# A four-layer graph network on one core: where a node's last edge is found, which operands build the one-hots, and how long the edge slots are

### What does this kernel compute?

```python
edge_index = jnp.stack([src, dst])
# layer 0: agg = 0; agg[src] += edge_attr_64; agg[dst] += edge_attr_64; then an MLP on [x, agg]
# layer 1: mean of edge_attr_16 over the edges of each dst; then an MLP on [x, mean, u]
# layer 2: sum over the edges of each dst of  x[src] @ weight[edge_type]
# layer 3: an edge MLP on [x[src], x[dst], edge_attr_32]; mean and max over each dst; a node MLP
x = _layernorm(x + layer(x))          # after each of the four
```

### What was edited?

1. The histogram of `dst` (196 of 388 batches of one-hots) is gone. `dst` is sorted, so it is viewed as 640 rows of 625. Early in sort B, 640 sampled values are counted with one-hots and TensorE, which gives, for each of 98 x 128 nodes, the row where its last edge lies. GpSimd fetches these rows (98 gathers of 128 rows of 2500 bytes, a ring of 7 buffers), and ScalarE counts in each row the elements below the limit (Sign with an accumulated output). 50 rows are counted ahead of the first turn of sort B, 48 between the turns after it; 58 rows are fetched ahead of the first scatter, 8 more in each of five scatter groups.
2. The one-hots of `src` compare int32 digits with a table of counts that lies in PSUM, where before bf16 digits were compared with a bf16 table in SBUF; one batch for each slot in 48 chunks, where before there were 7 or 8 for a chunk of four slots in 52 chunks.
3. ScalarE, not SyncE, issues the loads in layers 0 and 1 and in stage 3.
4. Slots of 25 steps (was 5) in stage 2, the last one worked off in parts of 5, and of 16 steps (was 8) in stage 3.
5. In these loops the step semaphore is cleared at each turn (`fresh`), where before a wait counted from a register.

```diff
-SL = 5
-NS = 5
+SL2 = 25
+NS2 = 5
+PART2 = 5
-SL3 = 8
+SL3 = 16
 NS3 = 4
...
+    def fresh(self):
+        self.wait(self.n)
+        self.eng.sem_clear(self.sem)
+        self.base = self.n = 0
...
-        HIST = ((C1, C1 + 28, 7, 0), (C1 + 28, C1 + 36, 8, 1), (C1 + 36, C1 + 52, 8, 2))
+        HIST = ((C1, C1 + CB // (HB * HPER), 1), (C1 + CB // (HB * HPER), C1 + (CB + CA) // (HB * HPER), 2))
...
-                h = hot[:, i % 2]
-                v.tensor_tensor(h[:, 0:NB], count_hi[:, :, :], over(digits[:, d, at], 1, NB), ALU.is_equal)
-                v.tensor_tensor(h[:, NB:], count_lo[:, :, :], over(digits[:, d + 1, at], 1, P),
+                h = hot[:, i % 2]
+                v.tensor_tensor(h[:, :, 0:NB], over(k.ps[:, 6, 0:NB], 1, HB), over(digits[:, 0, at], 2, NB), ALU.is_equal)
+                v.tensor_tensor(h[:, :, NB:], over(k.ps[:, 6, 0:P], 1, HB), over(digits[:, 1, at], 2, P),
                                 ALU.is_equal).then_inc(hot_ready, 1)
...
+            def fetch_row(i):
+                if i >= RING:
+                    pool.wait_ge(fined, i - RING + 1)
+                gather(pool, ring[i % RING], ins["dst"].rearrange("(r c) -> r c", c=SC), row_i[:, i:i + 1], row_got[i % RING])
+
+            pool.wait_ge(rows_ready, 1)
+            for i in range(ROWS_AT):
+                fetch_row(i)
             pool.wait_ge(tabs_zero, 16 * ZQ * NTAB)
             for g, n in enumerate(LEFTS):
                 pool.wait_ge(sums_ready, g + 1)
                 pool.wait_ge(row_ready, g + 1)
                 for t in range(n):
                     i = left_at[g] + t
+                    if g < (NB - ROWS_AT) // FINE_TURN:
+                        for r in range(t * FINE_TURN // n, (t + 1) * FINE_TURN // n):
+                            fetch_row(ROWS_AT + g * FINE_TURN + r)
...
+            def fine(i):
+                act.wait_ge(row_got[i % RING], 16 * (i // RING + 1))
+                if i >= 2:
+                    act.wait_ge(fined, i - 1)
+                act.activation(junk[:, i % 2, :], ring[i % RING], ACT.Sign, scale=-1.0, bias=limit[:, i:i + 1],
+                               accum_out=found[:, i:i + 1]).then_inc(fined, 1)
...
+            for i in range(FINE_AT):
+                fine(i)
+            at = FINE_AT
             for e in range(2 * LGP):
                 sortB.fetch(act, e)
                 if e % 2 == 0:
                     keep_sums(e // 2)
+                elif at < NB:
+                    for i in range(at, at + FINE_TURN):
+                        fine(i)
+                    at += FINE_TURN
```

More of the change, by code:

```diff
@@ L35 @@
 HB = 16
+HPER = 4
 ZQ = 8
-DG = -(-T // HB) * HB
-CONSTS = 16
+SR, SC = 640, 625
+RING = 7
+FINE_AT = 50
+FINE_TURN = 8
+ROWS_AT = 58
+CONSTS = 18
 PER_SLOT = 4.3
@@ L43 @@
 CH = SL * NS
-CHUNKS = T // CH
-SL3 = 8
+SL2 = 25
+NS2 = 5
+CH2 = SL2 * NS2
+CHUNKS2 = T // CH2
+PART2 = 5
+SL3 = 16
 NS3 = 4
@@ L232, in edges_01 @@
         sameB, sameA = sb("sameB", [P, CB], BF16), sb("sameA", [P, CA], BF16)
-        digits = sb("digits", [P, 4, DG], BF16)
-        count_hi, count_lo = sb("count_hi", [P, NB, HB], BF16), sb("count_lo", [P, P, HB], BF16)
-        hot = sb("hot", [P, 2, NB + P, HB], BF16)
+        digits = sb("digits", [P, 2, CB + CA], I32)
+        count = sb("count", [P, P], I32)
+        hot = sb("hot", [P, 2, HB, NB + P], BF16)
+        some5, digit5 = sb("some5", [P, SR // P], I32), sb("digit5", [P, 2, SR // P], I32)
+        cum5 = sb("cum5", [NB, P])
+        row_f, row_i = sb("row_f", [P, NB]), sb("row_i", [P, NB], I32)
+        limit_i, limit, found = sb("limit_i", [P, NB], I32), sb("limit", [P, NB]), sb("found", [P, NB])
         v64, v16 = sb("v64", [P, NQ, SG, D]), sb("v16", [P, NQ, SG, A16])
@@ L264, in edges_01 @@
         lv16 = dflat[:, LEFT * D:LEFT * R1W].rearrange("p (t f) -> p t f", f=A16)
-        hflat = hot[:, :, :, :].rearrange("p a b t -> p (a b t)").bitcast(F32)
+        hotf = hot[:, :, :, :].rearrange("p a t b -> p (a t b)")
+        hflat = hotf.bitcast(F32)
         mates = hflat[:, 0:2 * SG * P].rearrange("p (a t i) -> p a t i", a=2, t=SG)
-        lo_i = hflat[:, 0:P * HB].bitcast(I32)
-        hi_i = hflat[:, P * HB:(P + NB) * HB].bitcast(I32)
+        hot5 = hotf[:, 4 * SG * P:4 * SG * P + (SR // P) * (NB + P)].rearrange("p (t b) -> p t b", b=NB + P)
+        ring = [run80[:, :, :, :].rearrange("p q t f -> p (q t f)")[:, r * SC:(r + 1) * SC].bitcast(I32) for r in range(4)] + \
+               [runS[:, :, :, :].rearrange("p q t f -> p (q t f)")[:, r * SC:(r + 1) * SC].bitcast(I32) for r in range(3)]
         ends_i = hflat[0:NB, 0:4 * P].bitcast(I32).rearrange("h (a l) -> h a l", a=4)
@@ L325, in sort_B, with sample_digits, sample_rows @@
                         sortB.compare(v, s, i)
+                        if i == 1:
+                            sample_digits()
+                        if i == 7:
+                            sample_rows()
                         if i == LEFT_AT:
                             left_prepare()
+            def sample_digits():
+                v.wait_ge(l_some, 16)
+                v.wait_ge(consts, 4)
+                s.done(v.tensor_scalar(digit5[:, 0], some5[:, :], 7, None, ALU.logical_shift_right))
+                s.link(v.tensor_scalar(digit5[:, 1], some5[:, :], P - 1, None, ALU.bitwise_and))
+                v.tensor_tensor(hot5[:, :, 0:NB], over(count[:, 0:NB], 1, SR // P), over(digit5[:, 0], 2, NB),
+                                ALU.is_equal).then_inc(hot5_ready, 1)
+                v.tensor_tensor(hot5[:, :, NB:], over(count[:, :], 1, SR // P), over(digit5[:, 1], 2, P),
+                                ALU.is_ge).then_inc(hot5_ready, 1)
+                v.tensor_scalar(limit[:, :], limit_i[:, :], 0.5, None, ALU.add).then_inc(limit_ready, 1)
+            def sample_rows():
+                v.wait_ge(counted5, 1)
+                s.link(v.tensor_scalar(row_f[:, :], k.ps[:, 3, 0:NB], -1.0, 0.0, ALU.add, ALU.max))
+                v.tensor_copy(row_i[:, :], row_f[:, :]).then_inc(rows_ready, 1)
             def left_prepare():
@@ L401, in _ @@
             bounds(0, dst_i, T, k.same, same_ready, 0)
+            v.wait_ge(fined, NB)
             s.done(v.memset(run80[:, NQ - 1, SG - 1, :], 0.0))
@@ L496, in chores @@
                 v.wait_ge(summed, len(LEFTS))
[L497 to L505, removed]
+                v.wait_ge(sums_ready, len(LEFTS))
+                s.done(v.tensor_copy(k.ps[:, 6, 0:P], count[:, :]))
+                s.done(v.tensor_scalar(digits[:, 0], k.src_i[:, LEFT:T], 7, None, ALU.logical_shift_right))
+                yield 3.4, None
+                s.done(v.tensor_scalar(digits[:, 1], k.src_i[:, LEFT:T], P - 1, None, ALU.bitwise_and))
+                yield 3.4, None
                 s.link(v.memset(k.same[:, T:], 0.0))
@@ L509, in chores @@
                 yield 3.4, None
-                v.wait_ge(digits_done, 4)
-                length(0, dst_i[:, :], T, digits_i[0])
-                yield 3.4, None
+                s.done(v.tensor_scalar(found[:, :], found[:, :], 0.5, SC / 2, ALU.mult, ALU.add))
+                length(0, dst_i[:, :], T, Xf[:, 0:T].bitcast(I32))
+                v.scalar_tensor_tensor(out=found[:, :], in0=row_f[:, :], scalar=float(SC), in1=found[:, :], op0=ALU.mult,
+                                       op1=ALU.add).then_inc(ends_found, 1)
+                yield 3.8, None
                 v.memset(k.X[96:P, LASTN:NB, :], 0.0).then_inc(x_clear, 1)
@@ L530, in _, with batch @@
             s.link(v.tensor_copy(k.tails[1][:, :], runS[:, NQ - 1, SG - 1, :]))
-            def batch(c, a, per, i, first, columns):
-                n = first + per * (c - a) + i
-                if not (isinstance(c, int) and first == 0 and c == a and i < 2):
+            def batch(c, a, i, first):
+                n = first + HPER * (c - a) + i
+                if first or not is_first(c - a) or i >= 2:
                     v.wait_ge(counted, n if i == 0 else n - 1)
-                at = bass.ds(columns + HB * (per * (c - a) + i), HB)
-                d = 2 if first else 0
+                at = bass.ds(HB * n, HB)
@@ L538, in batch, with body @@
                 h = hot[:, i % 2]
-                v.tensor_tensor(h[:, 0:NB], count_hi[:, :, :], over(digits[:, d, at], 1, NB), ALU.is_equal)
-                v.tensor_tensor(h[:, NB:], count_lo[:, :, :], over(digits[:, d + 1, at], 1, P),
+                v.tensor_tensor(h[:, :, 0:NB], over(k.ps[:, 6, 0:NB], 1, HB), over(digits[:, 0, at], 2, NB), ALU.is_equal)
+                v.tensor_tensor(h[:, :, NB:], over(k.ps[:, 6, 0:P], 1, HB), over(digits[:, 1, at], 2, P),
                                 ALU.is_equal).then_inc(hot_ready, 1)
-            def body(c, a, per, first, columns, base):
-                s.turn(base + PER * (c - a))
+            def body(c, a, first):
@@ L545, in body @@
                 for q in range(NQ):
                     slot(c, q)
[L547 to L558, removed]
```

(211 more changed lines are left out.)

85 lines of the change are left out of this document (30 added, 55 removed).

### What does the profiler show before the change?

One profiled execution on the slowest core, in us unless ns is written; L12 is line 12 of the kernel. 1 busy time (PEld: TensorE's weight loads), 2 busy tenths in 40 slices (PEclk: granted clock), 3 DMA queues, 4 the chain that ended last, 5 costly groups with the idle time before them and its releaser, 6 DMA issues. The chain is left out here.

```text
span 13887.8 us, 113700 instructions
## 1 busy us (share of the span) xinstructions
PE 4363.9 (31%) x16033; PEld 3449.7 (25%) x16060; DVE 6236.6 (45%) x22012; ACT 1489.0 (11%) x5273; POOL 10397.4 (75%) x10001
## 2 busy tenths in 40 slices
PE   2000035555555127000000000002555555555556
PEld 1000035455555113000000000001334344344443
DVE  8666445555555435222222222222555555555554
ACT  0011100000000114000000000000111111111111
POOL 4777768888888776777777777777777777777774
PEclk6555555555555558555555555555555555555555
DMA  2333323333333334222222222221222222222221
GB/s 76 101 100 102 106 84 91 91 89 90 87 88 87 111 103 164 66 65 66 65 67 65 66 65 66 65 66 38 67 65 66 66 64 66 66 65 66 66 65 35
DMA packets 878710, 1071.91 MB, mean 77 GB/s; under 512 B 255803, under 2 KB 541464, under 8 KB 877735
## 3 DMA queue, kind: packets, MB, share of 16 engines
q1 hardware_dynamic: 553526, 795.62, 17.3%
q0 software_dynamic: 325104, 275.46, 10.2%
HBM read 517.28 MB, written 552.93 MB: 77 GB/s over the span
## 5 line engine op out<-in xcount | busy, mean ns | idle before, releaser
L116 POOL DMA_INDIRECT g<-in_edge_attr,idxs x3072 | 3785.0, 1232 | 1009.8 <-issue 856.1
L116 POOL DMA_INDIRECT msg<-Y,idx x3125 | 2956.8, 946 | 1017.8 <-issue 950.2
L116 POOL DMA_INDIRECT yg<-ytab,idx x3125 | 2956.5, 946 | 963.0 <-issue 934.1
L1319 DVE SCALAR_TENSOR_TENSOR run<-run,same,msg 128x64 f32<-128x64 f32 x3125 | 893.6, 286 | 3019.4 <-DMA msg<-Y,idx 2929.9
L799 PE MATMUL ps<-hot 128*98 128x128 bf16 x6208 | 1524.1, 419 | 1512.0 <-DVE hot L540 1512.0
L443 DVE SCALAR_TENSOR_TENSOR run<-run,sameD 128x80 f32<-128x80 f32 x3072 | 906.5, 295 | 2184.8 <-issue 1376.8
L799 PEld LDWEIGHTS ps<-hot 128*98 128x98 bf16 x6208 | 1444.4, 260 | 1591.8 <-DVE hot L540 1591.7
L1711 DVE SCALAR_TENSOR_TENSOR run<-run,same,ps 128x32 f32<-128x32 f32 x3125 | 774.6, 248 | 1553.7 <-PE ps L1616 1457.7
L931 PE MATMUL ps<-tail,before 128*128 128x64 f32 (+2 forms) x10 | 2.8, 421 | 4406.7 <-PEq L1245 3923.0
L931 PEld LDWEIGHTS ps<-tail,before 128*128 128x128 f32 x10 | 2.4, 319 | 4407.3 <-issue 4407.3
L1597 PE MATMUL ps<-eaT,W1e 128*128 128x256 f32 (+1 forms) x784 | 469.0, 702 | 1320.8 <-DMA yg<-ytab,idx 1320.2
(11 more groups left out here) (300 smaller groups left out, 6553.4 us busy)
## 6 DMA issues: line engine op xcount, KB each, us to landing
R<-run SPq DMA_DIRECT2D x390, 320.0 KB, 2.3
R<-run SPq DMA_DIRECT2D x626, 160.0 KB, 1.8
R<-run SPq DMA_DIRECT2D x390, 256.0 KB, 2.0
v<-in_edge_attr SPq DMA_DIRECT2D x384, 256.0 KB, 3.0
RA<-runS SPq DMA_DIRECT2D x256, 256.0 KB, 2.9
Y<-tab SPq DMA_DIRECT2D x98, 512.0 KB, 2.9
msg<-Y,idx POOLq DMA_INDIRECT x3125, 2.4
Z<-zeros SPq DMA_DIRECT2D x125, 400.0 KB, 2.8
```

The costliest lines, as they stand in the source:

```text
L116: eng.indirect_dma_start(out=out, out_offset=None, in_=table, in_offset=bass.IndirectOffsetOnAxis(ap=index, axis=0)).then_inc(sem, 16)
L1319: ins_ = v.scalar_tensor_tensor(out=run[:, q, t, :], in0=prev, scalar=same[:, q, t:t + 1], in1=msg[:, q, t, :], op0=ALU.mult, op1=ALU.add)
```

### What were the times without the change?

| What | us |
|---|---|
| median of 3 runs | 13862.13 |
| the profiled execution | 13889.53 |
| its span | 13887.8 |
| GpSimd busy | 10397.4 (75%) |
| of it: gathers of `edge_attr_64`, layers 0 and 1, x3072 | 3785.0, mean 1.232 each |
| of it: gathers of stage 2, x3125 | 2956.8, mean 0.946 each |
| of it: gathers of stage 3, x3125 | 2956.5, mean 0.946 each |
| VectorE busy | 6236.6 (45%) |
| TensorE busy | 4363.9 (31%) |
| ScalarE busy | 1489.0 (11%) |

### Faster or slower?

The edit saved 4.6% of the run time.

The changed kernel takes 13241.22 us, the median of 10 runs (13235.3 to 13323.11), against 13869.65 us of the kernel before in the same session; the ratio is 0.9538, with a 95% interval of 0.9515 to 0.9562. It is 4.6% faster. The profiled executions spanned 13887.8 us before and 13263.6 us after, 624.2 us less.

A forecast was written before the change was run, and what follows sets the result against it. The prediction took GpSimd, issuing gathers back to back, to bound the edge stages. It summed 13862 - 665 (one-hot stalls) + 25 (row fetches) - 5 (longer slots and drain) to about 13215 us, between 13130 and 13390.

The forecast's parts named there:

- GpSimd's gathers bound the stage, and the one-hots cost 665 us of it: One-hot chunks of layers 0 and 1: bf16 writes from two SBUF operands cost 1664 gathers 0.40 us each, 665 us.
- A comparison that reads its table from PSUM doesn't hold GpSimd: Remaining one-hot batches: with their table in PSUM they no longer hold GpSimd up, so nearly all 665 us return.
- VectorE stays hidden at 7.6 us of a slot of 10 us: One-hot slots: 4.3 us a batch plus 3.3 us of running sums on VectorE fit within a 10 us slot.
- The row fetches cost +25 us at the front: First 350 us: 98 fetches, 123 us, would fit GpSimd's idle time, but sort B and ScalarE's counting disturb; +25 us.
- Longer slots give about -10 us: Edge stages: longer slots save little, with spacing 1.2506 us in stage 2 against 1.25 within a slot; about -10 us.
- The drain of stage 3: End of stage 3: longer slots lengthen its drain, which gives back 5 to 10 us of their saving.
- The loads moved to ScalarE change nothing at the end: Loads issued by ScalarE: claimed to change nothing at the end; no term in the sum.

### Why was the prediction right?

The main cause is settled: comparisons with both operands in SBUF stalled GpSimd's gathers, and the change takes about half of them away and makes the rest harmless by placing one operand in PSUM. With the table put back into SBUF, all else as changed, the kernel took 13861.77 us, as long as before (ratio 0.9988); with only half of the bf16 comparisons dropped from the kernel before it took 13567.39 us, about half of the gain. That the time came within 26 us of the 13215 us forecast is in part luck: the front cost 14 us less than was put on it, which hides part of what the other terms missed.

- *GpSimd's gathers bound the stage, and the one-hots cost 665 us of it* (1664 gathers at 1.65 us instead of 1.25). Right, with 654.7 us of busy time less in the trace after, 646.6 us from the first gather to the last. The loss was not spread over the 1664: it lay in 208 gathers, as many as there are slots with comparisons, of up to 4.82 us. What is missing are gathers still at 1.263 us in the one-hot chunks, where 1.25 was counted (about 20 us over 1536 gathers), and a pause in the gathers as these chunks begin, which grew from 70.5 to 78.5 us.
- *A comparison that reads its table from PSUM doesn't hold GpSimd.* Right, and it was the open step: no row read from the kernel before showed such an operation beside a gather. After, a gather that starts and ends under a 2.27 us comparison lasts 0.95 us; with each comparison done twice the mean gather took 1012 ns, against 1019 ns with one set.
- *VectorE stays hidden at 7.6 us of a slot of 10 us.* Right: a batch took 1.78 + 2.28 = 4.06 us where 4.3 were estimated, and with the running sums (3.3 us) makes 7.4 us. With each comparison done twice VectorE needs 11.2 us a slot, which shows the edge: there the indices come late and the kernel takes 207 us more.
- *The row fetches cost +25 us at the front.* Over-sized: the first gather starts 11.0 us later. 98 fetches with a mean of 1.06 us fit almost wholly into GpSimd's idle time.
- *Longer slots give about -10 us.* Wrong in sign, and the -10 us did not follow from the spacings named for it: 1.2506 against 1.25 us is 2 us over 3125 gathers. Stage 2's gathers took 9.1 us more from first to last (a mean of 949 ns, 946 before; why is open), stage 3's the same. In stages 2 and 3 GpSimd already issued a gather every 1.25 us with nothing between slots to be saved. The drain of stage 3, from the last gather to the fetch of rows that need fixing, grew from 16.15 to 19.45 us; 5 to 10 us were expected.
- *The loads moved to ScalarE change nothing at the end.* Nothing in the trace speaks against it: the gathers wait for ScalarE's indices for 160.2 us, 151.9 before, and the longer pause named above accounts for the difference. It was not run by itself, nor was the step semaphore that is cleared at each turn.

The Trainium skill, on the page "SBUF — State Buffer", section "Who interferes with whom", states that a VectorE instruction with two SBUF inputs contends with a GpSimd instruction that reads SBUF, since its second input comes through the shared read interface, and that one with at most one SBUF input, outside the two-port modes, doesn't. This case agrees on both: 4.40 us for a gather beside a table in SBUF, 0.95 us beside the same table in PSUM, with the comparisons equally long.

### What carries over to other kernels?

When GpSimd issues indirect DMAs back to back, look in the timeline for single ones of several us and for the VectorE operation that ends just before they do; moving one operand of it to PSUM can be worth more than making it faster. Here the new form even took nearly twice as long, 4.06 us a batch against 2.2 (not because of PSUM, as it took as long with the table in SBUF), and with half as many batches the kernel became 4.6% faster. See that the slower form still fits under the gathers: at 11.2 us of VectorE against 10 us of gathers it no longer did. Price such an operation by how long it stalls GpSimd, not by VectorE's busy share. Before lengthening slots, check whether the gathers' spacing at a slot's border differs from that inside one; where it doesn't, there is nothing to win.

### What did the runs show of the hardware?

- A stalled gather ends 0.8 us after the last of the comparisons, not at once: 3012.79 against 3011.96 us in the kernel before, 3010.21 against 3009.39 with the f32 table in SBUF. Two comparisons that follow each other without a gap hold it as one: 4.40 us beside a pair of 4.06 us.
- Short operations with both operands in SBUF hardly show: gathers beside the running sums, 16 operations of 0.27 to 0.35 us in a slot, lasted 0.94 to 1.07 us in the changed kernel (those from 3000.97 to 3004.54 us).
- An operand in PSUM cost VectorE nothing here: the 2048-element comparison took 2276 ns with the table in PSUM and 2282 ns with it in SBUF, both f32.
- The one-hot matmuls became twice as fast, with the same shapes and type; what changed for them is the layout of their operands, which was not tried alone. Before, the operands of a matmul lay 16 elements apart, and TensorE was busy for 1091.06 us in 4440 matmuls (0.246 us each); after, they are contiguous, and it was 345.08 us in 2838 (0.122 us each), at the same granted clock of 0.50 of full speed, that is 1.2 GHz. TensorE wasn't the limit in either kernel.
- What is left: the 3072 gathers still have a mean of 1019 ns, against 946 in stages 2 and 3, about 224 us in all. Sort A's minimum and maximum operations, with both operands in SBUF, overlap the first 1024 of them; that these cause it was not tried. And GpSimd still starts no gather for 78.5 us from 1817.0 us on, as the one-hot chunks begin. In this time ScalarE, which hands out the indices, waits 97.6 us for a store of the running sums, and SyncE takes up to 21.65 us to issue one such store, behind a load of `x` that took it 61.49 us to issue. Why was not tried either.
